# Norm and projection of the second layer in one stage, with the attention's buffers prepared inside it

## The chip, the core and the metric

One core of one Trainium2 chip runs the whole program. The metric is device time in microseconds (us). The core has five engines that run their own instruction streams and meet through semaphores: TensorE (PE; its weight loads are shown apart, as PEld), VectorE (DVE), ScalarE (ACT), GpSimd (POOL) and SyncE (SP), which here only issues DMAs and waits.

## What is computed

Two transformer layers on x of (4, 1024, 128): four sequences of 1024 tokens. The change lies in the attention of the second layer, ahead of its scores:

```
x = x + L0_attn(layernorm(x));  x = x + L0_ffn(layernorm(x))
x = x + L1_attn(layernorm(x));  x = x + L1_ffn(layernorm(x))

def L1_attn(x):                       # 16 heads of 8 columns
    q   = x @ wq                      # (128 -> 128)
    lat = x @ w_down                  # (128 -> 64)
    k, v = lat @ wk_up, lat @ wv_up   # (64 -> 128) each
    q, k = rope(q), rope(k)
    scores = where(page(key) <= page(query), q k^T / sqrt(8), min)   # pages of 32 tokens
    return (softmax(scores) @ v) @ wo
```

## The kernel before

The program is a row of stages. Each stage is one block of five instruction streams; `in_stage` (L2010) allocates its semaphores, and behind it clears them and lets all engines meet in a barrier. The residual x stays in SBUF, tokens on the partitions, as 32 tiles of 128 tokens. Three stages concern the change.

**Norm** (`layernorm`, L149, and `Norm`, L91). VectorE takes statistics of all 32 tiles (`bn_stats` L114, `bn_aggr` L118), ScalarE the standard deviation, VectorE the normalised x (L143). TensorE turns it to columns by transposes (L207), ScalarE copies it out of PSUM, and a split into two float32r parts is made beside it. All three go to `xt1` in DRAM.

**Projection** (`project1`, L719), a loop over the four sequences. SP loads five weights and the rotation table (1 MB) and reads the turned x of a sequence back from `xt1`. TensorE makes the latent (L790), then for queries (i = 0) and keys (i = 1) a plain and a partner product, then the values. VectorE rotates: plain times cosine (L844), partner times sine (L845), their sum (L848). The rotated matrix is split into three bf16 parts: ScalarE casts the high part (L823), VectorE subtracts it (rest, L850), ScalarE casts the rest to the middle part (L825), VectorE subtracts that into the low part (L853). SP stores three parts for queries and three for keys (`qk_parts`) and the values (`values`), of which each head has 32 columns (`V_COLS`): 8 of values, one of ones, the others zero. There is one buffer for the parts of a sequence, so SP (L777) waits until all its stores have landed before ScalarE may write the next high part (`part_free`).

**Attention** (`attention1`, L857), 16 units of a sequence and four heads (`QUAD`). Its preparation (L1174 to L1213): VectorE clears the rows 64 to 127 of the first pair of operand buffers (`a1_q0`, `a1_k0`), writes ones and the page mask; GpSimd clears two more pairs (L1189); SP issues, for each unit, 18 loads that stack the parts of q and k to 72 rows, and one load of values (`load_unit`, L956). TensorE finds the maxima of the scores (L1057, with the mask L1060), VectorE reduces them (L1118), and only then the scores themselves are made (L1029), exponentiated (L1012), masked by GpSimd (L992), and multiplied by the values (L1043): one matmul for each of four heads, whose outputs stand on rows h * V_COLS of one PSUM bank. The loads of a unit are issued as soon as the unit three before it has finished with its buffers. Behind the attention `project_out1` takes the heads (first row L1262).

Of the kernel before, what the change touches and what calls it, by code (L numbers as in the profile page):

```python
# [7 lines left out]
ACT = mybir.ActivationFunctionType  # L8
ALU = mybir.AluOpType
# [706 lines left out]
V_COLS = 32  # L716


def project1(nc, kit, sem, ident, xt_dram, wq_dram, wdown_dram, wk_dram, wv_dram, rope_dram, parts_dram, v_dram):  # L719

    with ExitStack() as ctx:
# [3 lines left out]
        wd = k.sb("p1_wd", [P, L])  # L729
        wk = k.sb("p1_wk", [L, 2, P])  # L730
        wv = k.sb("p1_wv", [L, P])
        rope = k.sb("p1_rope", [P, 2, SEQ])
        xt = k.sb("p1_xt", [P, 2 * SEQ])
        lat = k.sb("p1_lat", [L, SEQ])
        t_cos, t_sin = k.sb("p1_tcos", [P, SEQ]), k.sb("p1_tsin", [P, SEQ])
        rest = k.sb("p1_rest", [P, SEQ])
        part = [k.sb(f"p1_part{i}", [P, PARTS, SEQ], BF16) for i in range(2)]
        vp = k.sb("p1_v", [P, TILES, HEADS1, V_COLS])
        plain = k.ps("p1_plain", [P, SEQ])
        partner = k.ps("p1_partner", [P, SEQ])  # L740
        lat_ps = k.ps("p1_lat_ps", [L, SEQ])
        v_ps = k.ps("p1_v_ps", [P, SEQ])
        w_loaded, x_loaded, v_set = sem("p1_w_loaded"), sem("p1_x_loaded"), sem("p1_v_set")
        lat_done, lat_out, v_done, v_out = (sem(f"p1_{n}") for n in ("lat_done", "lat_out", "v_done", "v_out"))
        plain_done, cos_done, sin_done, rot_done = (sem(f"p1_{n}") for n in ("plain", "cos", "sin", "rot"))
        hi_done, rest_done, mid_done, lo_done = (sem(f"p1_{n}") for n in ("hi", "rest", "mid", "lo"))
        stored, x_free, part_free, v_free = (sem(f"p1_{n}") for n in ("stored", "x_free", "part_free", "v_free"))

        with nc.Block() as block:

            @block.sync
            def _(sp):
                for dst, src in ((wq, wq_dram), (wd, wdown_dram), (wk, wk_dram), (wv, wv_dram), (rope, rope_dram)):
                    sp.dma_start(dst[:], src).then_inc(w_loaded, 16)
                sp.sem_inc(part_free, 1)
                sp.sem_inc(plain_done, 1)
                sp.dma_start(xt[:, 0:SEQ], xt_dram[0, 0]).then_inc(x_loaded, 16)
                with sp.Fori(0, BATCH) as b:

                    kit.ge_apart(sp, plain_done, b * 2 + 1)  # L760
                    kit.ge_apart(sp, x_loaded, b * 16 + 16)
                    nxt = b + 1
                    sp.dma_start(xt[:, bass.ds((nxt & 1) * SEQ, SEQ)], of(xt_dram, nxt & (BATCH - 1))[0])\
                        .then_inc(x_loaded, 16)
                    for i in range(2):
                        sp.wait_ge(hi_done, b * 2 + i + 2)
                        sp.wait_ge(mid_done, b * 2 + i + 1)
                        kit.ge_apart(sp, lo_done, b * 2 + i + 2)
                        for a in range(PARTS):
                            dst = of(parts_dram, b)[i * PARTS + a]  # L770
                            sp.dma_start(dst, part[i][:, a, :]).then_inc(stored, 16)
                    sp.wait_ge(v_out, b + 2)
                    dst = of(v_dram, b)
                    for q in range(QUADS):
                        sp.dma_start(dst[q], vp[:, :, q * QUAD:(q + 1) * QUAD, :]).then_inc(stored, 16)
                    sp.wait_ge(stored, b * (16 * (2 * PARTS + QUADS)) + 16 * (2 * PARTS + QUADS))
                    sp.sem_inc(part_free, 1)  # L777
                sp.wait_ge(x_loaded, 16 * (BATCH + 1))

            @block.tensor  # L780
            def _(pe):
                pe.wait_ge(w_loaded, 16 * 5)
                with pe.Fori(0, BATCH) as b:
                    pe.wait_ge(x_loaded, b * 16 + 16)

                    def x_cols(half):
                        return xt[:, bass.ds((b & 1) * SEQ + half * HALF, HALF)]

                    for half in range(2):
                        mm = nc.tensor.matmul(lat_ps[:, half * HALF:(half + 1) * HALF], wd[:], x_cols(half),  # L790
                                              start=True, stop=True)
                    mm.then_inc(lat_done, 1)
                    for i in range(2):
                        pe.wait_ge(sin_done, b * 2 + i + 1)
                        if i == 1:
                            pe.wait_ge(lat_out, b + 1)
                        for to, which in ((plain, 0), (partner, 1)):
                            for half in range(2):
                                cols = slice(half * HALF, (half + 1) * HALF)
                                w_, x_ = (wq, x_cols(half)) if i == 0 else (wk, lat[:, cols])  # L800
                                mm = nc.tensor.matmul(to[:, cols], w_[:, which, :], x_, start=True, stop=True)
                        mm.then_inc(plain_done, 1)
                    pe.wait_ge(v_out, b + 1)
                    for t in range(TILES):
                        mm = nc.tensor.matmul(v_ps[:, t * P:(t + 1) * P], lat[:, t * P:(t + 1) * P], wv[:],
                                              start=True, stop=True)
                    mm.then_inc(v_done, 1)

            @block.scalar
            def _(act):  # L810
                act.wait_ge(v_set, 2)

                act.sem_inc(v_done, 1)
                act.sem_inc(v_out, 1)
                act.sem_inc(hi_done, 1)
                with act.Fori(0, BATCH) as b:
                    act.wait_ge(lat_done, b + 1)
                    act.wait_ge(v_done, b + 1)
                    nc.scalar.copy(lat[:], lat_ps[:]).then_inc(lat_out, 1)
                    act.wait_ge(part_free, b + 1)  # L820
                    for i in range(2):
                        act.wait_ge(rot_done, b * 2 + i + 1)
                        nc.scalar.copy(part[i][:, 0, :], t_cos[:]).then_inc(hi_done, 1)  # L823
                        act.wait_ge(rest_done, b * 2 + i + 1)
                        nc.scalar.copy(part[i][:, 1, :], rest[:]).then_inc(mid_done, 1)  # L825
                    act.wait_ge(v_done, b + 2)
                    nc.scalar.copy(vp[:, :, :, 0:DH1], v_ps[:].rearrange("p (t h d) -> p t h d", t=TILES, d=DH1))\
                        .then_inc(v_out, 1)

            @block.vector  # L830
            def _(dve):
# [6 lines left out]
                with dve.Fori(0, BATCH) as b:  # L838
                    for i in range(2):
# [14 lines left out]
                            .then_inc(lo_done, 1)  # L854


def attention1(nc, kit, sem, ident, parts_dram, v_dram, out, scale):  # L857

# [1270 lines left out]
```

## Time and profile before

| | us |
|---|---|
| median of three runs | 2326.09 (2317.63 to 2333.74) |
| the profiled execution | 2329.12 |
| its span in the trace | 2327.4 |

| engine | PE | PEld | DVE | ACT | POOL |
|---|---|---|---|---|---|
| busy share of the span | 78% | 48% | 61% | 52% | 21% |

The shares are means over stages with different limits. The page's picture of the span in 40 slices shows TensorE full in the first half (the first layer's attention), almost empty for some slices in the middle, full again in the second attention. 239.46 MB go through the DMA queues. Times in views are microseconds from the start of the span.

### The profile page before, as it was taken

The numbers are of one execution on the slowest core, as the hardware profiler recorded it, in microseconds if no ns is written. First come the engines' busy times: TensorE is split into PE (matmuls) and PEld (weight loads), VectorE is DVE, ScalarE is ACT, GpSimd is POOL, SyncE is SP. The second block draws the span as 40 slices with busy tenths as digits, with TensorE's granted clock in tenths as the row PEclk, the third lists the DMA queues.
The fourth block names the chain that finished last, engine by engine and source line by source line (L and its number), as shares of the span: only waits on it lengthen the run. The fifth ranks groups of instructions, "written<-read, shape, count | busy, mean of one in ns | idle before, by whom it ended". The sixth has DMA issues, their size and how long they took to land. (4 is left out here: it accounts for less than half of the span.)

```text
span 2327.4 us, 39770 instructions
## 1 busy us (share of the span) xinstructions
PE 1820.9 (78%) x11300; PEld 1119.8 (48%) x11300; DVE 1414.0 (61%) x2718; ACT 1201.5 (52%) x1688; POOL 498.4 (21%) x804
## 2 busy tenths in 40 slices
PE   1599999999999999534817449999999984508993
PEld 1366666666666666334813213433333334306993
DVE  4266776667776666632554458877788835304665
ACT  1478777778777777213512205655566662102441
POOL 0112111112111111124400011221222221371442
PEclk9999999999999999757956558999999996658996
DMA  4656666556666555311143523223322207010224
GB/s 165 146 141 157 158 157 155 141 141 155 158 157 157 140 142 132 109 35 54 54 146 126 184 71 60 55 42 55 57 45 54 55 3 162 28 51 21 60 61 128
DMA packets 158933, 239.46 MB, mean 103 GB/s; under 512 B 21691, under 2 KB 107932, under 8 KB 158205
## 3 DMA queue, kind: packets, MB, share of 16 engines
q1 hardware_dynamic: 148102, 222.90, 39.2%
q0 software_dynamic: 6592, 13.56, 1.7%
q10 hardware_dynamic: 4160, 2.10, 0.3%
q8 instruction: 31, 0.51, 0.1%
q14 instruction: 48, 0.39, 0.1%
HBM read 87.18 MB, written 50.17 MB: 59 GB/s over the span
## 5 line engine op out<-in xcount | busy, mean ns | idle before, releaser
L1012 ACT ACTIVATE a_p<-a_score 128x1024 f32<-128x1024 f32 (+3 forms) x384 | 300.9, 810 | 251.4 <-PE a_score L1029 247.6
L1118 DVE TENSOR_REDUCE a_mx<-a_misc 128x1 f32<-128x512 f32 (+3 forms) x768 | 376.7, 550 | 83.4 <-PE a_misc L1060 57.5
L438 ACT ACTIVATE a_p<-a_score 128x1024 f32<-128x1024 f32 (+3 forms) x384 | 290.7, 809 | 182.8 <-PE a_score L464 179.6
L1057 PE MATMUL a_misc<-a_k,a_q 72*128 72x512 bf16 (+3 forms) x768 | 252.6, 350 | 81.1 <-DMA a_v<-values 61.2
L464 PE MATMUL a_score<-a_q,a_kh 128*128 128x512 f32 (+3 forms) x768 | 274.6, 369 | 22.8 <-DMA a_q<-a_stage 19.3
L480 PE MATMUL a_out<-a_p,a_v 128*64 128x512 f32 (+3 forms) x1536 | 292.3, 502 | 0.0
L395 POOL TENSOR_SCALAR_AFFINE_SELECT a_p<-a_p 128x256 f32<-128x256 f32 x256 | 124.5, 516 | 720.2 <-ACT a_p L451 720.2
L451 ACT ACTIVATE a_p<-a_p 128x2560 f32<-128x2560 f32 (+1 forms) x128 | 274.6, 2146 | 1.1
L464 PE MATMUL a_score<-a_q,a_kl 128*128 128x512 f32 (+3 forms) x768 | 254.6, 348 | 0.0
L1029 PE MATMUL a_score<-a_q,a_k 128*128 128x512 bf16 (+3 forms) x768 | 234.0, 331 | 1.5 <-ACT a_p L1012 1.3
L610 DVE TENSOR_TENSOR a_part<-a_part,a_p 128x1024 f32<-128x1024 f32 (+3 forms) x256 | 224.2, 876 | 8.4 <-ACT a_p L451 1.8
L582 DVE TENSOR_TENSOR a_stage<-a_misc,a_stage 128x512 fp32r<-128x512 f32 x128 | 88.3, 692 | 203.9 <-ACT a_stage L409 203.8
L992 POOL TENSOR_SCALAR_AFFINE_SELECT a_p<-a_p 128x256 f32<-128x256 f32 x256 | 114.0, 448 | 447.5 <-ACT a_p L1012 446.6
L464 PEld LDWEIGHTS a_score<-a_q,a_kh 128*128 128x128 f32 x768 | 145.7, 190 | 132.9 <-issue 93.4
L1057 PEld LDWEIGHTS a_misc<-a_k,a_q 72*128 72x128 bf16 x768 | 75.9, 99 | 259.7 <-DVE a_mx L1118 162.3
L1043 PE MATMUL a_out<-a_p,a_v 128*32 128x512 f32 (+3 forms) x1536 | 166.2, 505 | 0.7 <-POOL a_p L992 0.7
L480 PEld LDWEIGHTS a_out<-a_p,a_v 128*64 128x64 f32 x1536 | 93.9, 137 | 138.3 <-issue 121.5
L464 PEld LDWEIGHTS a_score<-a_q,a_kl 128*128 128x128 f32 x768 | 146.2, 190 | 14.5
L1602 POOL DMA_INDIRECT f_y_entries<-e_ys,e_entry x110 | 110.7, 1006 | 182.8 <-ACT e_ys L1644 96.8
L616 DVE RECIPROCAL a_rsum<-a_misc 128x512 f32<-128x512 f32 x32 | 107.5, 3358 | 37.0 <-PE a_misc L525 37.0
L1060 PE MATMUL a_misc<-a_page_mask,a_identb 128*128 128x128 bf16 x512 | 117.4, 230 | 0.0
L1618 PE MATMUL e_h<-e_xst,e_wa 128*128 128x128 f32 x738 | 105.4, 283 | 7.0 <-issue 5.2
(205 smaller groups left out, 2796.2 us busy)
## 6 DMA issues: line engine op xcount, KB each, us to landing
a_kh<-a_stage SPq DMA_DIRECT2D x128, 256.0 KB
a_kl<-a_stage SPq DMA_DIRECT2D x128, 256.0 KB
a_q<-a_stage SPq DMA_DIRECT2D x128, 256.0 KB
a_xt<-xt SPq DMA_DIRECT2D x32, 512.0 KB
a_q<-qk_parts SPq DMA_DIRECT2D x144, 64.0 KB
a_k<-qk_parts SPq DMA_DIRECT2D x144, 64.0 KB
values<-p_v SPq DMA_DIRECT2D x16, 512.0 KB, 5.3
a_v<-values SPq DMA_DIRECT2D x16, 512.0 KB
```

Source lines behind the costliest of these rows:

```text
L395: last = nc.gpsimd.affine_select(out=blk, in_=blk, compare_op=ALU.is_ge, fill=0.0, base=0, pattern=[[0, 2], [1, P]], channel_multiplier=-1)
L438: nc.scalar.activation(chunk_of(prob[p], c), score_ps[:, c % 2, :, 0:width], ACT.Tanh, scale=scale / clamp).then_inc(tanh_done, 1)
L451: nc.scalar.activation(prob[p][:, a:at + 2 * width], prob[p][:, a:at + 2 * width], ACT.Exp, scale=clamp).then_inc(exp_done, 1)
L464: last = nc.tensor.matmul(score_ps[:, i % 2, h, 0:width], st[p][:, h, j * P:(j + 1) * P], q_st[p][:, h, q0:q0 + width], start=st is kh_st, ...
L480: mm = nc.tensor.matmul(out_ps[h * DH:(h + 1) * DH, half, HALF - width:HALF], v[p][:, j, h * DH:(h + 1) * DH], chunk_of(prob[p], i)[:, h, ...
L610: ins = nc.vector.tensor_tensor(part[:, :, cols], a, b, ALU.add)
L1012: nc.scalar.activation(prob[s % RING][:, :, 0:width], score_ps[:, s % 2, :, 0:width], ACT.Exp, scale=scale).then_inc(exp_done, 1)
L1029: mm = nc.tensor.matmul(score_ps[:, s % 2, h2, 0:width], k_st[b3][:, h, j * P:(j + 1) * P], q_st[b3][:, h, q0:q0 + width], start=True, sto ...
L1043: mm = nc.tensor.matmul(out_ps[h * V_COLS:(h + 1) * V_COLS, HALF - width:HALF], v_st[b3][:, j, h, :], prob[slot][:, h % 2, 0:width], start ...
L1057: mm = nc.tensor.matmul(misc[:, bank, 0:keys], q_st[bn][0:ROWS, h, t * P:(t + 1) * P], k_st[bn][0:ROWS, h, key0:key0 + keys], start=True, ...
L1060: mm = nc.tensor.matmul(misc[:, bank, keys - P:keys], identb[:], page_mask[:], start=False, stop=True)
L1118: nc.vector.tensor_reduce(m[c][:, h, t:t + 1], misc[:, bank, 0:keys], AX_X, ALU.max).then_inc(free, 1)
```

## The change

The two stages become one, `norm_project1`, written out for the four sequences without a loop. The turned x stays in SBUF, and `xt1`, its stores and its reading back go, as do the float32r parts. The buffers that outlive the stage (parts and values, doubled by sequence, and the attention's operand buffers, identity, page mask and ones) are held in a new class `Projected` around the stage and the attention; its semaphores are cleared behind the attention, with one more barrier. The split's first subtraction (rest) moves from VectorE to GpSimd. The down weights are doubled to 128 output columns, so that the latent stands twice, on rows 0 to 63 and 64 to 127; the plain product of the keys uses the one half, the partner product the other, and the values' tiles alternate. Rotation works in halves of 512 columns. GpSimd makes the clears, masks and ones at the start of the stage; SP issues the ones and the loads of units 0 and 1 between the stores of sequence 1 and those of sequence 2. Values have 16 columns a head in place of 32, but the outputs still start on rows h * 32 (`OUT_ROWS`), so VectorE clears the output bank once.

```diff
-V_COLS = 32
+V_COLS, OUT_ROWS = 16, 32
+class Projected:
...
+        self.part = [[kit.sb(f"p1_part{i}{par}", [P, PARTS, SEQ], BF16) for par in range(2)] for i in range(2)]
+        self.values = [kit.sb(f"p1_values{par}", [P, QUADS, TILES, QUAD, V_COLS]) for par in range(2)]
...
+    def load_rows(self, sp, parts_dram, v_dram, n, b3):     # the 19 DMAs of load_unit
...
+def norm_project1(nc, kit, sem, x, ident, eps, ..., parts_dram, v_dram, kept):
...
+            def _(sp):
+                for dst, frm in ((wd[:, 0, :], wdown_dram), (wd[:, 1, :], wdown_dram), (wq[:], wq_dram),
+                                 (wk[0:L, :], wk_dram[:, 0, :]), (wk[L:P, :], wk_dram[:, 1, :]),
+                                 (wv[0:L, :], wv_dram), (wv[L:P, :], wv_dram)):
+                    sp.dma_start(dst, frm).then_inc(w_loaded, 16)
+                sp.dma_start(rope[:], rope_dram).then_inc(rope_loaded, 16)
+                for b in range(BATCH):
+                    for i in range(2):
+                        for n, done in enumerate((hi_done, mid_done, lo_done)):
+                            sp.wait_ge(done, 2 * b + i + 1)
+                            sp.dma_start(parts_dram[b, i * PARTS + n], part[i][b % 2][:, n, :]).then_inc(kept.stored[b], 16)
+                        if i == 0:
+                            sp.wait_ge(v_out, QUADS * (b + 1))
...
+                    if b == 1:
...
+                        for st in kept.k_st:
+                            sp.dma_start(st[kept.ROWS:kept.ROWS + PARTS, :, :], kept.ones_rows[:]).then_inc(ones_loaded, 16)
+                        sp.wait_ge(kept.stored[0], 16 * kept.STORES)
+                        for n in range(2):
+                            kept.load_rows(sp, parts_dram, v_dram, n, n)
...
+            def _(pool):
...
+                for b in range(BATCH):
+                    for i in range(2):
+                        n = 2 * b + i
+                        pool.wait_ge(hi_done, n + 1)
+                        ge(pool, lo_done, n - 1)
+                        nc.gpsimd.tensor_tensor(rest[i][:], rot[i][:], part[i][b % 2][:, 0, :], ALU.subtract)\
+                            .then_inc(rest_done, 1)
...
+            def _(pe):
...
+                def rotated(b, i):
+                    for half in range(2):
...
+                        ge(pe, sin_done, n - 1)
+                        for to, which in ((plain, 0), (partner, 1)):
+                            if i == 0:
+                                w_, x_ = wq[:, which, :], xt[b % 2][:, cols]
+                            else:
+                                rows = slice(which * L, (which + 1) * L)
+                                w_, x_ = wk[rows, :], lat[b % 2][rows, cols]
+                            mm = nc.tensor.matmul(to[:, half, :], w_, x_, start=True, stop=True)
+                        mm.then_inc(projected, 1)
...
+                pe.wait_ge(w_loaded, 16 * W_LOADS)
+                turn(0)
+                for b in range(BATCH):
+                    latent(b)
+                    rotated(b, 0)
+                    value(b)
+                    if b + 1 < BATCH:
+                        turn(b + 1)
+                    rotated(b, 1)
...
@@ attention1
-                mm = nc.tensor.matmul(out_ps[h * V_COLS:(h + 1) * V_COLS, HALF - width:HALF],
+                mm = nc.tensor.matmul(out_ps[h * OUT_ROWS:h * OUT_ROWS + V_COLS, HALF - width:HALF],
...
+                for b in range(1, BATCH):
+                    sp.wait_ge(kept.stored[b], 16 * kept.STORES)
                 steps(sp, sp_step)
...
+                nc.vector.memset(out_ps[:], 0.0).then_inc(out_cleared, 1)
                 dve.sem_inc(rs_done, 1)
                 steps(dve, dve_step)
@@ transformer_kernel
-        in_stage(layernorm, "ln1", x, ident, eps, xt1)
-        in_stage(project1, ident, xt1, wq, w_down, wk_up, wv_up, rope, parts, values)
...
+            in_stage(norm_project1, x, ident, eps, wq, w_down, wk_up, wv_up, rope, parts, values, kept)
...
+            nc.clear_and_free_semaphores(kept.all_semaphores())
+            nc.all_engine_barrier()
```

VectorE's order in the loop over sequences, before, for queries and keys of one sequence (line, operation, output <- inputs, output shape):

```order
L844 TENSOR_TENSOR p1_tcos<-p1_plain,p1_rope 128x1024
L845 TENSOR_TENSOR p1_tsin<-p1_partner,p1_rope 128x1024
L848 TENSOR_TENSOR p1_tcos<-p1_tcos,p1_tsin 128x1024
L850 TENSOR_TENSOR p1_rest<-p1_tcos,p1_part0 128x1024
L853 TENSOR_TENSOR p1_part0<-p1_rest,p1_part0 128x1024
```

VectorE's order now, around the query rotation of sequence 1; `part10` is the keys' part buffer of sequence 0, `xn0` the normalised x of sequence 2, `mv1` the statistics of sequence 3:

```order
L968 RECIPROCAL p1_rstd0<-p1_std0 128x8
L972 TENSOR_SCALAR p1_xn0<-x,p1_mv0,p1_rstd0 128x128 x8
L986 TENSOR_TENSOR p1_rot0<-p1_plain,p1_rope 128x512
L989 TENSOR_TENSOR p1_tsin0<-p1_partner,p1_rope 128x512
L986 TENSOR_TENSOR p1_rot0<-p1_plain,p1_rope 128x512
L989 TENSOR_TENSOR p1_tsin1<-p1_partner,p1_rope 128x512
L996 TENSOR_TENSOR p1_rot0<-p1_rot0,p1_tsin0 128x512
L996 TENSOR_TENSOR p1_rot0<-p1_rot0,p1_tsin1 128x512
L977 TENSOR_TENSOR p1_part10<-p1_rest1,p1_part10 128x1024
L961 BN_STATS p1_stats1<-x 128x6 x8
L964 BN_AGGR p1_mv1<-p1_stats1 128x2 x8
```

The rest is gone from VectorE. The low part of a sequence's keys now stands behind the next sequence's query rotation, and the statistics stand behind that low part.

ScalarE's order now, in the same sequence; `part01` and `part11` are the queries' and keys' parts of sequence 1:

```order
L937 COPY p1_lat1<-p1_lat_ps 128x1024
L925 CAST p1_part01<-p1_rot0 128x1024
L944 COPY p1_values1<-p1_lat_ps 128x32x8 x4
L929 CAST p1_part10<-p1_rest1 128x1024
L919 COPY p1_xt0<-p1_turned 128x1024
L914 ACTIVATE p1_std1<-p1_mv1,eps 128x8
L929 CAST p1_part01<-p1_rest0 128x1024
L925 CAST p1_part11<-p1_rot1 128x1024
```

and before, in a sequence:

```order
L819 COPY p1_lat<-p1_lat_ps 64x1024
L822 ISA
L823 CAST p1_part0<-p1_tcos 128x1024
L825 CAST p1_part0<-p1_rest 128x1024
L822 REGISTER_ALU
L823 CAST p1_part1<-p1_tcos 128x1024
L825 CAST p1_part1<-p1_rest 128x1024
L826 REGISTER_ALU
L827 COPY p1_v<-p1_v_ps 128x128x8
```

The middle cast of a sequence's keys (`part10`, L929) stands behind the next sequence's high cast and its four value copies; before, it followed its own high cast.

GpSimd, before, at the start of the attention, and then now, at the start of the new stage (its rests behind it):

```order
L1189 MEMSET a_q 128x2048
L1189 MEMSET a_k 128x2048
L1189 MEMSET a_q 128x2048
L1189 MEMSET a_k 128x2048
L992 AFFINE_SELECT a_p<-a_p 128x2x128 x16
```

```order
L829 MEMSET p_values 128x2048 x2
L832 MEMSET p_values 128x128 x2
L833 MEMSET a_page_mask 128x128
L834 CAST a_identb<-ident 128x128
L837 MEMSET a_page_mask 32x96
L837 MEMSET a_page_mask 32x64
L837 MEMSET a_page_mask 32x32
L840 MEMSET a_q 64x2048 x3
L840 MEMSET a_k 64x2048 x3
L841 MEMSET a_ones_rows 3x4096
L851 TENSOR_TENSOR p_rest<-p_rot,p_part 128x1024 x8
```

All clears moved ahead by two stages and, with the masks, the ones and the rests, to one engine.

## Rows read from the trace of the kernel before

**Rows 1.** Windows: stretch and us; busy PE PEld DVE ACT POOL; granted clock; DMA; GB/s

```profile
1180.00:1221.50 41.50, 7.87 (x32) 6.27 (x32) 24.98 (x82) 8.03 (x9) 0.00 (x0) 0.50 0.38 152
1221.50:1341.50 120.00, 70.22 (x144) 32.95 (x144) 51.90 (x42) 24.09 (x24) 0.00 (x0) 0.61 0.47 155
1341.50:1367.00 25.50, 0.00 (x0) 0.00 (x0) 7.49 (x8) 1.28 (x1) 7.12 (x4) 0.50 0.34 78
1367.00:1395.00 28.00, 25.10 (x92) 8.47 (x92) 25.42 (x57) 0.00 (x0) 0.00 (x0) 0.50 0.16 54
```

**Rows 2.** Timeline at the seams: start, us, engine, line, operation, [idle before <- releaser]

```profile
1181.51 1.65 DVE L114 BATCH_NORM_STATS2 ln_stats<-x 128x6 f32 x8 [1.35 <-PEq L2019]
...
1183.30 0.64 DVE L118 BATCH_NORM_AGGREGATE ln_mv<-ln_stats 128x2 f32<-128x6 f32 x8
...
1197.58 1.97 PE L207 MATMUL ln_turned<-ident,ln_xn 128*128 128x128 f32 x8 [35.61 <-DVE ln_xn L143]
...
1221.54 0.35 SPq L754 DMA_DIRECT2D p_wq<-in_wq  x1
...
1231.27 3.40 PE L790 MATMUL p_lat_ps<-p_xt,p_wd 128*64 x4 [18.24 <-DMA p_xt<-xt]
...
1341.91 1.80 POOL L1189 MEMSET a_q<- 128x2048 f32 x1 [178.38 <-POOLq L2019]
...
1351.64 3.50 SPq L968 DMA_DIRECT2D a_q<-qk_parts  x9
...
1367.19 0.26 PE L1057 MATMUL a_misc<-a_k,a_q 72*128 72x128 bf16 x1 [50.37 <-DMA a_v<-values]
...
1914.20 0.69 DVE L1262 COPY po_here<-heads 128x1024 f32<-128x1024 f32 x1 [0.90 <-PEq L2019]
```

**Rows 3.** Timeline of sequence 1's queries in the projection

```profile
1261.28 1.23 DVE L848 TENSOR_TENSOR p_tcos<-p_tcos,p_tsin 128x1024 f32<-128x1024 f32 x1
...
1267.77 1.04 ACT L823 CAST p_part<-p_tcos 128x1024 bf16<-128x1024 f32 x1 [10.71 <-SPq L777]
...
1268.85 1.23 DVE L850 TENSOR_TENSOR p_rest<-p_tcos,p_part 128x1024 f32<-128x1024 f32 x1 [6.34 <-ACT p_part L823]
...
1271.19 1.23 DVE L853 TENSOR_TENSOR p_part<-p_rest,p_part 128x1024 bf16<-128x1024 f32 x1 [1.11 <-ACT p_part L825]
```

**Rows 4.** Groups by line and shape: busy us, mean ns, idle before and its releaser

```profile
L582 DVE TENSOR_TENSOR a_stage<-a_misc,a_stage 128x512 fp32r<-128x512 f32 x128 | 88.3, 692 | 203.9 <-ACT a_stage L409 203.8
...
L608 DVE COPY a_part<-a_p 128x256 f32<-128x256 f32 x32 | 9.1, 286 | 0.0
...
L438 ACT ACTIVATE a_p<-a_score 128x256 f32<-128x256 f32 x64 | 24.2, 378 | 0.0
...
L385 POOL TENSOR_TENSOR a_wl<-a_w,a_wh 128x256 fp32r<-128x256 f32 x32 | 23.6, 737 | 5.3 <-POOL a_wh L383 4.8
...
L1540 POOL TENSOR_TENSOR f_xn_all<-f_xn_all,f_shift 128x32 f32<-128x32 f32 x1 | 0.3, 271 | 1.4 <-DMA f_x_rows<-f_xn_all,f_rows_of 1.4
```

**Rows 5.** Windows in the projection, columns as in group 1

```profile
1251.40:1255.00 3.60, 3.60 (x6) 0.82 (x5) 1.66 (x2) 1.84 (x2) 0.00 (x0) 0.54 0.00 0
1255.00:1258.60 3.60, 3.60 (x8) 1.37 (x8) 1.23 (x1) 2.06 (x3) 0.00 (x0) 1.00 0.27 101
1261.30:1271.60 10.30, 10.29 (x24) 5.95 (x24) 2.85 (x3) 2.09 (x2) 0.00 (x0) 0.51 0.69 215
```

**Rows 6.** Timeline at the start of the second layer's expert stage

```profile
1937.62 7.73 POOL L1974 MEMSET f_blank<- 128x9159 f32 x1 [27.12 <-POOLq L2019]
...
1940.98 4.40 DVE L121 COPY g_mv_all<-g_mv 128x16 f32 x1 [0.51 <-DVE g_mv L118]
...
1948.63 0.18 DVE L121 COPY g_mv_all<-g_mv 128x16 f32 x1 [0.25 <-DVE g_mv L118]
```

**Rows 7.** Waits in the second attention: us in total, times, longest

```profile
PE a_misc L1057 <- DMA a_v<-values: 10.8, 7, 4.4
```

**Rows 8.** Timeline in the second attention, a group of probability-value matmuls

```profile
1605.72 1.07 PE L1043 MATMUL a_out<-a_p,a_v 128*32 128x512 f32 x8
```

More of the change, by code:

```diff
@@ L737, in project1 @@
[L737 to L744, printed above, removed]
@@ L780, in _, with turn @@
             @block.tensor
             def _(pe):
[L782 to L787, printed above, removed]
+                def turn(b):
+                    pe.wait_ge(xn_done, TILES * (b + 1))
+                    ge(pe, xt_done, b)
+                    for t in range(TILES):
+                        mm = nc.tensor.transpose(turned[:, t * P:(t + 1) * P], xn[b % 2][:, t, :], ident[:])
+                    mm.then_inc(turn_done, 1)
@@ new lines, in value @@
+                def value(b):
+                    pe.wait_ge(lat_out, b + 1)
+                    for t in range(TILES // 2):
+                        for half in range(2):
+                            tile = half * (TILES // 2) + t
+                            rows = slice(half * L, (half + 1) * L)
+                            mm = nc.tensor.matmul(lat_ps[:, tile * P:(tile + 1) * P], lat[b % 2][rows, tile * P:(tile + 1) * P],
+                                                  wv[rows, :], start=True, stop=True)
+                    mm.then_inc(v_done, 1)
@@ L817, in _ @@
+                turned_out(0)
+                deviation(1)
+                for b in range(BATCH):
                     act.wait_ge(lat_done, b + 1)
+                    ge(act, projected, 4 * (b - 2) + 4)
+                    nc.scalar.copy(lat[b % 2][:], lat_ps[:]).then_inc(lat_out, 1)
+                    high(b, 0)
                     act.wait_ge(v_done, b + 1)
[L819 to L825, printed above, removed]
@@ L826, in _ @@
[L826 to L828 removed]
+                    if b == 0:
+                        act.wait_ge(v_set, 4)
+                    for q in range(QUADS):
+                        got = lat_ps[:].rearrange("p (t q h d) -> p q t h d", t=TILES, q=QUADS, d=DH1)[:, q]
+                        nc.scalar.copy(values[b % 2][:, q, :, :, 0:DH1], got).then_inc(v_out, 1)
@@ new lines, in _ @@
+                statistics(0)
+                normed(0)
+                statistics(1)
+                dve.wait_ge(rope_loaded, 16)
+                for b in range(BATCH):
+                    if b + 1 < BATCH:
+                        normed(b + 1)
+                    rotate(b, 0)
+                    if b > 0:
+                        low(b - 1, 1)
+                    if b + 2 < BATCH:
+                        statistics(b + 2)
+                    rotate(b, 1)
+                    low(b, 0)
```

284 lines of the change are left out of this document (161 added, 123 removed).

## The prediction

> **What bounds the kernel now.** I read the stretches first [rows 1]: between the end of the first layer and the attention of the second, three stages follow each other behind barriers, 41.5 us of norm, 120 us of projection and 25.5 us in which the attention prepares itself. No engine fills any of them: VectorE, the busiest in the norm, works 25.0 of 41.5 us; TensorE 70.2 of the projection's 120; in the last 25.5 us no matmul runs at all. So this part is bound by waits, and the seams in the order of time [rows 2] give its length: from the first statistics at 1181.51 to the first score-maximum matmul at 1367.19 are 185.7 us. From there on the attention is dense (TensorE and VectorE both busy 25 of the next 28 us), and the change leaves its loops almost as they are. The forecast is therefore the new length of these 185.7 us, plus two small terms behind it.
>
> Why the projection waits, the rows of one sequence show [rows 3]: the rotated queries are ready at 1262.5 (1261.28 + 1.23), but the cast to the high part starts at 1267.77, after ScalarE sat idle 10.71 us for SP, which lets no sequence begin before every store of the one before has landed. Behind it the high, rest, middle and low parts run strictly in turn.
>
> **What goes.** The three float32r stores of every sequence and the read back, the barrier between norm and projection, the wait for landed stores (part and values are now doubled), and most of the 25.5 us: clearing, masks and the loads of units 0 and 1 move into the stage. All of that is replaced by one stage, whose length I build on VectorE's new order, t = 0 at the first statistics.
>
> **Prices.** Statistics of a sequence: 1.65 + 0.64, with a gap 2.4 us [rows 2]. Rotation: six instructions of 512 columns at 0.69 [rows 4], 4.0 with the overlap of neighbours. Low: 1.23 [rows 3]. ScalarE's casts 1.05 each [rows 3]; its value copy is now four of 256 elements, 0.378 each [rows 4], 1.4 in a row. The scaling (eight tensor_scalar of 128 columns) has no row: at most the eight bn_stats' 1.65 [rows 2], at least eight times half of the 0.286 of a 256-column copy, 1.1 [rows 4]; I take 1.65, the shape being the same 128 columns, and with its reciprocal 1.9. The rest moves to GpSimd, which ran no 1024-column subtraction: 256 columns took 0.737 and 32 took 0.271 [rows 4], so 2.08 ns a column and 2.3 us; the lower bound is VectorE's own 1.23 [rows 3], the upper, twice the estimate, 4.6.
>
> **Lead-in.** TensorE waits for seven small weight loads; before, five loads and the first sequence were there 9.7 us after the first issue (1221.54 to 1231.27 [rows 2]), the 1 MB table among them, so some 7 us. Then eight transposes 2.0 [rows 2], ScalarE's copy 1.0, the latent 3.6 at a granted clock of 0.54, nearly the 1.2 GHz level, and half of a rotation's 3.7 at 1.00, the 2.4 GHz level [rows 5]: the first cosine at t = 15.5. VectorE has by then twice 2.4 + 1.9 and two short waits for ScalarE, about 10, so it is not late even if it loses two GpSimd memsets of 1.8 [rows 2]. The second half comes 1.9 later, and the first rotation ends at t = 20.2.
>
> **From rotation to rotation** (ends of the query rotation of each sequence):
> - to the second: statistics 2.4, key rotation 4.0, low 1.2, scaling 1.9, 1.3 lost to the rest on GpSimd (below), rotation 4.0: 14.8, t = 35.0.
> - to the third: here a new wait comes in. The low part of the keys of the sequence before stands on VectorE right behind the rotation, and its middle cast stands on ScalarE behind the high cast of that rotation and the four value copies: 1.05 + 1.4 + 1.05 and gaps, 3.8 us in which VectorE has nothing. Queued behind it are statistics, the key rotation, low, scaling and the next rotation. 3.8 + 1.2 + 2.4 + 4.0 + 1.2 + 1.9 + 1.3 + 4.0 = 19.8, t = 54.8.
> - to the fourth: no statistics or scaling left: 14.2, t = 69.0.
> - the end: 3.8 + 1.2 + 4.0, then the last keys in strict turn, high 1.05, rest 2.3, middle 1.05, low 1.23 and gaps, 5.9: t = 83.9.
>
> **Covers.** GpSimd's preparation (eight memsets of 1.8, one of twice that, small ones: 19.5 us) ends near t = 20, before its first rest is wanted; without that cover the lead-in would grow by what is over. ScalarE has about 8 us of work in a sequence. TensorE has, by [rows 5], 3.6 + 3.7 for latent and queries, 10.3 for keys and values at 0.51, 2.0 for the transposes: 19.6, as long as the longest step. But keys and values are now two 64-row halves of the array; side by side they are half of that, 14.5; apart they are not. SP: ones and 38 loads follow the low part of the second sequence's keys (t = 60) and take about 16 us at 0.36 (the whole of both loads lay between 1351.64 and 1367.19 [rows 2]); then seven stores wait behind them, ready since t = 70, out by t = 80. Unit 0 has landed by t = 78.
>
> **Behind the stage.** Last store issued 0.6, barrier 1.3 (the idle before the first statistics [rows 2]), clearing of the output bank and first matmul 1.1: the first score matmul stands at t = 86.9 instead of 185.7, 98.8 less. The extra barrier behind the attention takes back 1.1 (0.90 before po_here [rows 2], and the clearing). Values are loaded with 16 instead of 32 columns, 256 KB less at the end of each unit's load. TensorE waited 10.8 us for these loads in all, seven times [rows 7]; 256 KB at 155 to 215 GB/s [rows 1, 5] are 1.2 to 1.7 us, so between 0 and 7 come back; I take 3, since VectorE is hardly less busy there. Sum 98.8 - 1.1 + 3 = 100.7. From the profiled execution's 2329.1 that is 2228; that execution lies 3 us over the median of the runs shown.
>
> **GpSimd and VectorE in each other's way.** A VectorE copy of 16 columns that takes 0.18 us took 4.40 and ended at 1945.38, when GpSimd's memset did (1937.62 + 7.73) [rows 6]. The scaling runs in just such company now, against memsets at the start and the rest later (1.3 above: GpSimd's 2.3 less the low part that runs beside its start). The Trainium skill, page "SBUF — State Buffer", section "Who interferes with whom", says that a copy or tensor_scalar in a two-port mode and any GpSimd instruction exclude each other for whole instructions, and two-input VectorE instructions exclude GpSimd's reads; the trace agrees for the copy. By that rule the eight scalings of 0.2 us stand in one queue with memsets of 1.8, which speaks against this change: the sum stays where it is if the two take turns, and is that of the first rival if they don't.
>
> **Rivals.**
> - *GpSimd keeps the way until its preparation is done.* Its memsets stand back to back, and if each takes its turn ahead of the waiting scaling, the first scaling ends at t = 21 and the first cosine comes at 21 + 2.0 + 1.0 + 3.6 + 1.9 = 29.5, 14 later: 2242. For it: the 4.40 us [rows 6]; against: that memset was the only one, with no other queued behind it, and with turns taken the cost lies inside the lead-in's slack of 5.
> - *TensorE paces the sequences.* The 64-row matmuls ran at a granted 0.51 though TensorE was busy without a gap, while full-array ones just before got 1.00 [rows 5]. If that stays and the halves don't run side by side, 19.6 plus waits for VectorE paces the two short steps as well, about 10 more: 2238.
> - *No exclusion, scaling at 1.1, TensorE always ahead:* 2.6 + 4 x 0.8 and some of the lead-in, 7 less: 2221.
> - *The move does not take:* unit 0's rows land late because 10 MB of stores share the queue. Its load took 15.5 us alone [rows 2]; at double that it ends at t = 93, 6 late: 2235.
> - *Slower:* each probability-value group is four matmuls, one per head, on four column strips; eight records fit in 1.07 us [rows 8]. Sixteen columns in a strip of 32 have no row here. If the strips then ran one after another, a group would take some 1.7 more, 192 groups 330: 2555. It decides (over 1% slower) from 124 / 192 = 0.65 us a group. Against it: the outputs still start on rows 0, 32, 64 and 96.
>
> **How the numbers follow.** Chances: forecast 0.50, GpSimd first 0.14, TensorE 0.14, no exclusion 0.12, late rows 0.06, strips apart 0.02, a smaller form of it that eats the gain (within 1%) 0.02. The range goes from the no-exclusion case less the other 4 of the loads and the scatter (runs of before spread by 8 us to either side), 2209, to GpSimd first with the 3 of the loads not given back and the same scatter, 2253. Runs of this kernel tell about 1%, 23 us, from no change; every case but the last two lies over 3% below, so faster 0.96, same 0.02, slower 0.02.
>
> **What would show it.** Right: from first statistics to first score maximum 82 to 92 us; key low parts preceded by about 3.8 us of idle on VectorE, put down to ScalarE's middle cast, in the last three sequences; rests of 2.3 us on GpSimd; no wait for a_v ahead of the first score matmul; the attention's length within 7 us of before. Wrong: scalings stretched over GpSimd's memsets to t = 20, TensorE rather than ScalarE ahead of the cosines, a rest over 4 us, or probability-value groups longer than 1.1 us.

## The result and the profile after

The changed kernel takes 2230.16 us (median of ten runs, 2224.28 to 2239.03), the kernel before 2325.92 (ten runs): a ratio of 0.9597 with a 95% interval of 0.957 to 0.9623. The forecast was 2228. By place, from the two profiled executions (2329.12 and 2232.83 us):

| stretch | before | after | difference | forecast |
|---|---|---|---|---|
| start to first statistics | 1181.5 | 1178.7 | -2.8 | 0 |
| first statistics to first score maximum | 185.7 | 97.5 | -88.2 | -98.8 |
| attention, to the first row of the output projection | 547.0 | 543.7 | -3.3 | -1.9 |
| the rest of the span | 413.2 | 411.0 | -2.2 | 0 |

So the total was met, but the stage, on which the forecast rests, missed by 10.6 us; better stretches elsewhere made up 6.4. The windows of the new stage, cut at the end of the first sequence's scalings, the ends of the query rotations of the four sequences, the last low part and the first score maximum (columns as in [rows 1]):

```profile
1178.70:1194.50 15.80, 0.00 (x0) 0.00 (x0) 15.33 (x33) 0.30 (x1) 15.52 (x16) 0.50 0.26 87
1194.50:1207.40 12.90, 11.69 (x46) 6.56 (x48) 6.97 (x25) 2.22 (x3) 3.44 (x1) 0.74 0.00 1
1207.40:1221.80 14.40, 11.35 (x52) 5.02 (x48) 14.36 (x38) 6.25 (x10) 4.26 (x2) 1.00 0.39 146
1221.80:1240.60 18.80, 13.07 (x44) 5.74 (x44) 15.61 (x39) 7.19 (x11) 4.25 (x2) 0.77 0.37 141
1240.60:1254.30 13.70, 10.55 (x40) 4.36 (x36) 9.72 (x14) 6.90 (x10) 4.25 (x2) 0.82 0.32 90
1254.30:1267.90 13.60, 0.30 (x2) 0.00 (x0) 7.20 (x10) 6.21 (x9) 4.24 (x2) 0.68 0.76 227
1267.90:1276.20 8.30, 0.00 (x0) 0.00 (x0) 0.47 (x1) 0.66 (x1) 0.00 (x0) 0.50 1.05 404
```

In the first VectorE counts as busy for 15.3 of 15.8 us, and TensorE has no instruction; in the last nothing works but the DMA engines, all busy, at 404 GB/s. Both are what the forecast did not have. The timeline has the first of them (the second line is the eighth of the eight scalings, by itself):

```profile
1181.53 12.93 DVE L972 TENSOR_SCALAR p_xn<-x,p_mv,p_rstd 128x128 f32<-128x128 f32 x8
...
1183.79 10.67 DVE L972 TENSOR_SCALAR p_xn<-x,p_mv,p_rstd 128x128 f32<-128x128 f32 x1
...
1183.82 5.32 POOL L840 MEMSET a_q<- 64x2048 f32 x3
...
1189.09 5.29 POOL L840 MEMSET a_k<- 64x2048 f32 x3
1194.43 3.50 POOL L841 MEMSET a_ones_rows<- 3x4096 bf16 x1
...
1194.61 1.94 PE L861 MATMUL p_turned<-ident,p_xn 128*128 128x128 f32 x8 [34.76 <-DVE p_xn L972]
...
1198.14 2.14 DVE L972 TENSOR_SCALAR p_xn<-x,p_mv,p_rstd 128x128 f32<-128x128 f32 x8
...
1203.17 0.69 DVE L986 TENSOR_TENSOR p_rot<-p_plain,p_rope 128x512 f32<-128x512 f32 x1 [2.89 <-PE p_partner L885]
```

The eighth scaling begins with the first of GpSimd's six clears and ends with the last; eight alone (sequence 1) take 2.14. The first cosine stands at t = 24.4 (15.5 was forecast), t counting from the first statistics at 1178.74. Further on the steps come as forecast:

```profile
1214.20 2.13 POOL L851 TENSOR_TENSOR p_rest<-p_rot,p_part 128x1024 f32<-128x1024 f32 x1 [3.43 <-ACT p_part L925]
1214.33 3.88 DVE L972 TENSOR_SCALAR p_xn<-x,p_mv,p_rstd 128x128 f32<-128x128 f32 x8
...
1224.94 1.23 DVE L977 TENSOR_TENSOR p_part<-p_rest,p_part 128x1024 bf16<-128x1024 f32 x1 [3.15 <-ACT p_part L929]
...
1252.71 0.59 PE L885 MATMUL p_plain<-p_lat,p_wk 64*128 64x512 f32 x1
1252.72 0.19 PEld L885 LDWEIGHTS p_partner<-p_lat,p_wk 64*128 64x128 f32 x1
1252.72 0.59 PE L885 MATMUL p_partner<-p_lat,p_wk 64*128 64x512 f32 x1
```

The rest takes 2.13, a scaling beside it loses 1.74, the keys' low part waits 3.15 for ScalarE, and the two 64-row halves run in the same 0.59 us. SP's queue at the end, and the first score maximum:

```profile
1261.61 1.45 SPq L811 DMA_DIRECT2D qk_parts<-p_part  x3
...
1263.10 0.46 SPq L814 DMA_DIRECT2D values<-p_values  x1
...
1263.60 6.25 SPq L811 DMA_DIRECT2D qk_parts<-p_part  x6
...
1266.67 1.23 DVE L977 TENSOR_TENSOR p_part<-p_rest,p_part 128x1024 bf16<-128x1024 f32 x1 [3.25 <-ACT p_part L929]
1269.89 0.64 SPq L814 DMA_DIRECT2D values<-p_values  x1
1270.57 3.92 SPq L811 DMA_DIRECT2D qk_parts<-p_part  x3
...
1276.27 0.29 PE L1198 MATMUL a_misc<-a_k,a_q 72*128 72x128 bf16 x1 [21.67 <-DVE a_out L1335]
```

Sequence 2's query parts were ready at 1249.7 and leave at 1261.6, behind the loads; from 1263.6 on a store takes about 1 us to issue, while the DMA engines are full, and the last is out at 1274.5, 6.6 us after the last low part. In the attention, these rows answer to [rows 7] and [rows 8]: the waits for the values shrink from 10.8 us to 9.2 only, and a group of eight records takes 1.05 us, no longer than before.

```profile
PE a_misc L1198 <- DMA a_v<-values: 9.2, 8, 2.2
```

```profile
1806.14 1.05 PE L1184 MATMUL a_out<-a_p,a_v 128*16 128x512 f32 x8
```

### The profile page after: what moved, and what is told of

Its sections match the earlier page's. It is cut to its first block and busy times, and to the rows that moved or that the text cites. A ratio compares the mean times of both kernels' runs of the same rounds, so it can differ in the third digit from the quotient of the medians.

```text
span 2231.0 us, 39420 instructions
## 1 busy us (share of the span) xinstructions
PE 1781.5 (80%) x11300; PEld 1094.3 (49%) x11300; DVE 1400.5 (63%) x2744; ACT 1197.4 (54%) x1699; POOL 525.5 (24%) x824
## 5 line engine op out<-in xcount | busy, mean ns | idle before, releaser
L1184 PE MATMUL a_out<-a_p,a_v 128*16 128x512 f32 (+3 forms) x1536 | 162.3, 494 | 0.7 <-POOL a_p L1133 0.7
L464 PEld LDWEIGHTS a_score<-a_q,a_kl 128*128 128x128 f32 x768 | 146.5, 191 | 14.4
L1726 POOL DMA_INDIRECT f_y_entries<-e_ys,e_entry x110 | 110.1, 1001 | 181.8 <-ACT e_ys L1768 91.3
```

The costliest lines, as they stand in the source:

```text
L464: last = nc.tensor.matmul(score_ps[:, i % 2, h, 0:width], st[p][:, h, j * P:(j + 1) * P], q_st[p][:, h, q0:q0 + width], start=st is kh_st, ...
L1184: mm = nc.tensor.matmul(out_ps[h * OUT_ROWS:h * OUT_ROWS + V_COLS, HALF - width:HALF], v_st[b3][:, j, h, :], prob[slot][:, h % 2, 0:width] ...
```

## The experiments

All edits are to the changed kernel. Times are us from the first statistics (attention: from the first score maximum to the output projection), from one profiled execution each.

| kernel | first rotation | last low part | score maximum | attention |
|---|---|---|---|---|
| changed kernel | 28.6 | 89.2 | 97.5 | 543.7 |
| the same again | 28.6 | 89.1 | 97.8 | 539.6 |
| preparation later, spread | 18.4 | 79.7 | 88.9 | 546.8 |
| middle cast first | 28.6 | 80.1 | 91.3 | 544.4 |
| unit 0's loads early | 28.3 | 88.8 | 90.9 | 542.0 |
| preparation back | 18.3 | 78.8 | 105.5 | 536.2 |
| rest on VectorE | 28.9 | 92.0 | 99.7 | 542.5 |
| 32 value columns | 27.5 | 87.0 | 103.7 | 547.1 |
| combined | 19.4 | 72.4 | 86.9 | 547.7 |
| clears apart | 23.6 | 83.8 | 93.1 | 542.5 |
| best | 18.1 | 69.5 | 71.7 | 537.6 |
| changed kernel behind the probe | 29.7 | 89.2 | 108.2 | 534.0 |

The last row is a warning. The probe (next) is a stage far ahead, and the changed stage runs behind it without an edit: its last low part stands where it did, but the score maximum comes 10.7 us later.

```profile
1322.78 12.21 SPq L811 DMA_DIRECT2D qk_parts<-p_part  x6
...
1341.84 0.29 PE L1198 MATMUL a_misc<-a_k,a_q 72*128 72x128 bf16 x1 [32.43 <-DVE a_out L1335]
```

```profile
1322.79:1341.80 19.01, 0.00 (x0) 0.00 (x0) 0.49 (x2) 0.69 (x1) 0.00 (x0) 0.50 0.84 247
```

Six stores took 12.21 us to issue there and 6.25 in the changed kernel; between the last low part and the score maximum the DMA engines moved 247 GB/s instead of 404. Why is not known. So a last low part is firm (89.2, 89.1, 89.2), but where the stores queue, a score maximum read from one execution is not firm to some us.

**Probe.** A stage of its own on scratch buffers runs pairs of GpSimd's instructions and VectorE's:

```diff
+        CASES = [((), (scaled,) * TILES),
+                 ((set_full,) * 3, (scaled,) * TILES), ((set_half,) * 3, (scaled,) * TILES), ((set_rows,), (scaled,) * TILES),
+                 ((less,) * 3, (scaled,) * TILES), ((set_full,) * 3, (stat,) * TILES), ((set_half,) * 3, (less_v,) * 4),
+                 ((less,) * 3, (less_v,) * 4)]
```

> The changed kernel with one more stage ahead of it, on scratch buffers, that measures how VectorE's scalings of 128 columns (tensor_scalar) and GpSimd's instructions stand beside each other: eight scalings alone; beside three memsets of 128x2048; beside three of 64x2048 on partitions 64 to 127; beside one of 3x4096 bf16; beside three 1024-column subtractions on GpSimd; then statistics, and two-input subtractions on VectorE, beside GpSimd's. In the changed kernel seven scalings took 0.33 each and the eighth 10.67, as long as six memsets. Theory A (GpSimd keeps the way as long as its instructions stand back to back): in every case with several GpSimd instructions one scaling lasts until the last of them has ended, 5 us and more, and eight take over 5 us; alone they take 1.7 to 2.2. Theory B (only the clears of 64 partitions do that, since two scalings in the changed kernel ran beside a memset of 128x2048 in 0.43 and less): over 5 us beside the 64-partition memsets alone, 2 to 3 us in the other cases. Statistics and two-input subtractions: no longer than alone by theory B, and by A stretched for GpSimd's subtractions at most.

```profile
21.30 2.14 DVE L2151 TENSOR_SCALAR pr_dst<-pr_src,pr_sc 128x128 f32<-128x128 f32 x8
...
23.56 5.58 POOL L2139 MEMSET pr_big<- 128x2048 f32 x3 [21.92 <-DVE pr_dst L2151]
23.99 5.80 DVE L2151 TENSOR_SCALAR pr_dst<-pr_src,pr_sc 128x128 f32<-128x128 f32 x8
29.85 5.58 POOL L2142 MEMSET pr_half<- 64x2048 f32 x3 [0.71 <-DVE pr_dst L2151]
...
30.43 5.67 DVE L2151 TENSOR_SCALAR pr_dst<-pr_src,pr_sc 128x128 f32<-128x128 f32 x8
...
49.12 5.30 POOL L2139 MEMSET pr_big<- 128x2048 f32 x3 [1.42 <-DVE pr_dst L2151]
49.16 2.16 DVE L2154 BATCH_NORM_STATS2 pr_st<-pr_src 128x6 f32<-128x128 f32 x10
...
54.97 4.63 DVE L2157 TENSOR_TENSOR pr_e<-pr_a,pr_b 128x1024 f32<-128x1024 f32 x4
...
59.98 8.24 POOL L2148 TENSOR_TENSOR pr_c<-pr_a,pr_b 128x1024 f32<-128x1024 f32 x3
60.39 10.04 DVE L2157 TENSOR_TENSOR pr_e<-pr_a,pr_b 128x1024 f32<-128x1024 f32 x4
```

Theory B falls: memsets of all 128 partitions hold scalings up just as the others do, so eight last as long as GpSimd's three. Theory A fell in one point: one or two scalings passed between each two memsets, here, and none waited for all. The changed stage behind the probe had one scaling of 10.68 us again. Statistics are not slowed, nor are two-input subtractions by memsets; by GpSimd's own subtractions they are, and both get slower.

**Preparation later.**

```diff
+                pool.wait_ge(xn_done, 2 * TILES)
                 for par in range(2):
                     nc.gpsimd.memset(values[par][:], 0.0).then_inc(v_set, 1)
...
+                    if b in (1, 2):
+                        pool.wait_ge(rest_done, 2 * b)
+                        pool.wait_ge(xn_done, (b + 2) * TILES)
+                        for st in (kept.q_st, kept.k_st)[b - 1]:
+                            nc.gpsimd.memset(st[64:P, :, :].bitcast(F32), 0.0).then_inc(cleared, 1)
```

> GpSimd's preparation waits until VectorE's first two scalings are done, and its six clears stand in two groups of three behind the rests of sequence 0 and of sequence 1, each after the next scaling. Theory (the clears keep VectorE's first scaling, and with it the whole chain, 8.4 us late): the first cosine comes at 15 to 17 us after the first statistics instead of 24.4, the first query rotation ends at 20 to 21 instead of 28.6, and the first score-maximum matmul stands at 88 to 90 instead of 97.5. Rival (the weights or the clock hold the first cosine back anyway): the first cosine at 22 us or later and the score maximum at 95 or later.

The first cosine came at 14.2 and the rotation ended at 18.4, 1 to 2 us earlier than expected, the score maximum at 88.9; the rival falls. GpSimd's preparation made the lead-in late. This edit moves all of it; that it was the clears, the next experiment and "preparation back" show, where the clearing of the value buffers stays at the start.

**Clears apart.**

```diff
+                for n, st in enumerate(kept.q_st + kept.k_st):
                     nc.gpsimd.memset(st[64:P, :, :].bitcast(F32), 0.0).then_inc(cleared, 1)
+                    pool.wait_ge(cleared, n + 1)
```

> The changed kernel with one edit: GpSimd waits for the end of each of its six clears before it starts the next, so that they no longer stand back to back (5.3 us for three, without a gap). In the probe one or two scalings passed between each two memsets; in the changed kernel one scaling waited for all six, 10.67 us. Theory (what holds VectorE is that the next clear has begun before the waiting scaling gets its turn): the eighth scaling of sequence 0 lasts 2 us instead of 10.67, the scalings of sequence 1 pass one or two at a time between the other clears, the first query rotation ends at 19 to 22 us after the first statistics (28.6 in the changed kernel), the score maximum stands at 89 to 92 (97.5). Rival (a scaling that meets the clears waits for all of them, gap or not): 10 us again, and rotation and score maximum within 1 us of the changed kernel's.

```profile
1177.59 4.20 DVE L973 TENSOR_SCALAR p_xn<-x,p_mv,p_rstd 128x128 f32<-128x128 f32 x8
...
1179.87 5.55 POOL L840 MEMSET a_q<- 64x2048 f32 x3
```

Eight scalings took 4.20 instead of 12.93 and the rival falls: here a gap of less than 0.1 us between clears (5.55 us for three of 1.80, 5.32 before) let a waiting scaling through. Those of sequence 1 still took 9.34, so rotation (23.6) and score maximum (93.1) came 1 to 2 us later than expected, and the rotation 5.2 later than with the preparation out of the way (18.4): taking turns is not free.

**Middle cast first.**

```diff
+                    if b > 0:
+                        middle(b - 1, 1)
                     high(b, 0)
...
-                    if b > 0:
-                        middle(b - 1, 1)
```

> ScalarE's middle cast of a sequence's keys is put ahead of the high cast of the next sequence's queries; nothing else. Theory (VectorE's chain of rotations carries the stage, and the 3.15 us of idle ahead of the keys' low part, in each of the last three sequences, is its one removable wait): the idle goes, from rotation to rotation 11.5 to 12.5 us instead of 13.7 to 18.8 for the later two steps, the last low part ends 9 us earlier (at 80 instead of 89.2 us after the first statistics). The end of SP's stores comes only 5 to 7 us earlier, so the first score maximum at 90 to 93 instead of 97.5. Rival (another wait takes its place at once, for TensorE or for the rests on GpSimd): the last low part at 86 or later.

As the theory has it: the 3.15 us of idle are gone, the last low part comes 9.1 us earlier and the score maximum 6.3; the rest of the gain is left standing in SP's queue. The two later steps from rotation to rotation took 15.6 and 11.1 us, where 11.5 to 12.5 was expected of both.

**Unit 0's loads early.**

```diff
                         if i == 0:
...
+                            if b == 1:
...
+                                kept.load_rows(sp, parts_dram, v_dram, 0, 0)
                     if b == 1:
+                        kept.load_rows(sp, parts_dram, v_dram, 1, 1)
```

> SP issues the ones and the 19 loads of unit 0 ahead of the stores of sequence 1's keys, where it waited about 10 us for their middle part; unit 1's loads stay behind them. Theory (the end of the stage is SP's queue: stores of sequences 2 and 3 stand behind 38 loads, ready up to 12 us before they are issued, and then leave at about 400 GB/s): the last store is issued 5 to 7 us earlier, 1 to 2 us behind the last low part (which stays at 88 to 90 us after the first statistics), and the first score maximum comes at 91 to 93 instead of 97.5. Rival (the stores themselves, 4.4 MB at the end, take that long however they are ordered): the score maximum at 96 or later.

Last low part within 0.4 us, score maximum 6.6 us earlier. SP was done with the last store at 89.1, 0.3 us behind the low part that it carries, so nothing queued any more, with the same stores: the end of the stage was the order in SP's queue, not the volume of the stores.

**Preparation back.**

```diff
@@ norm_project1: no masks, ones, clears and unit loads
@@ attention1
+                sp.wait_ge(ones_made, 1)
+                for i in range(BUFS):
+                    sp.wait_ge(cleared[i], 2)
+                    sp.dma_start(k_st[i][ROWS:ROWS + PARTS, :, :], kept.ones_rows[:]).then_inc(ones_loaded, 16)
+                    if i < 2:
+                        load_unit(sp, i, i, None)
```

> The preparation is undone: clears, masks, ones and the loads of units 0 and 1 stand at the start of the attention again, on VectorE, GpSimd and SP as before the change; the fused stage stays, with GpSimd's clearing of the value buffers and the rests. It tells what the preparation is worth, and that the clears caused the late lead-in. Theory: the first query rotation ends 18 to 20 us after the first statistics (28.6 in the changed kernel), the last low part at 79 to 81 (89.2), the stores leave behind it without a queue, and the attention's own start takes the 25 us of before again: first score maximum at 106 to 110 us (97.5). So the preparation is worth about 10 us where it stands, and about 25 where nothing is delayed by it. Rival (the lead-in is late for another reason): rotation at 26 or later and the score maximum at 114 or later.

The score maximum comes 8.0 us later, just under the expected range, the last low part 10.4 earlier, and the rotation ends at 18.3: the rival falls. So of the stage's 88.2 us the fusion brings 80 and the preparation, as placed, 8; the 8 is one execution against another, and smaller than the 10.7 by which the stores alone moved the score maximum behind the probe.

**Rest on VectorE.**

```diff
-                        nc.gpsimd.tensor_tensor(rest[i][:], rot[i][:], part[i][b % 2][:, 0, :], ALU.subtract)\
+                    nc.vector.tensor_tensor(rest[i][:], rot[i][:], part[i][b % 2][:, 0, :], ALU.subtract)\
```

> The rest goes back from GpSimd to VectorE, placed so that its cast has long been done (the queries' behind the low part and the statistics that follow the rotation, the keys' ahead of the next rotation). Theory (VectorE's order carries the stage): eight rests of 1.23 us come on it, 9.8; two scalings of 3.88 fall to 2.14 since GpSimd is silent, 3.5 back; the last rest takes 1.23 instead of 2.12. The last low part comes 4 to 7 us later, at 93 to 96 us after the first statistics instead of 89.2, and the first score maximum at 100 to 104 instead of 97.5. Rival (GpSimd's rest, not VectorE, sets the pace): the last low part at 87 or earlier.

Same sign, half the size or less: the last low part comes 2.8 us later (4 to 7 expected), the score maximum 2.1. The move to GpSimd is worth 2 to 3 us of the stage.

**32 value columns.**

```diff
-V_COLS, OUT_ROWS = 16, 32
+V_COLS, OUT_ROWS = 32, 32
```

> Values keep 32 columns a head as before the change: stores of 2 MB a sequence instead of 1 MB, 512 KB instead of 256 at the end of each unit's load, weight loads of 32 columns, and GpSimd's clearing of the value buffers takes twice as long. Theory: from the first score maximum to the first row of the output projection 546 to 549 us instead of 543.7, with the waits for the value loads back at 10 us or more; and at the end of the stage 2 MB more in the pile of stores, the score maximum 2 to 6 us later (99 to 104 after the first statistics), more if the longer clears also hold the first scaling. Rival (the smaller loads are hidden): the attention within 1 us of 543.7.

**The same again, and the kernel before again**, for the scatter.

> The changed kernel once more, without an edit, for what changes from execution to execution. The stage of norm and projection is the same to 0.5 us (score maximum 97 to 98 us after the first statistics). The attention, from there to the first row of the output projection, took 536 to 548 us in kernels that leave it untouched; if its waits for loads and the clock after them vary by chance, it differs here from the 543.7 of the first profile by some us in either direction; if the order of the stage ahead sets it, it is 543 to 544.5 again.

> The kernel before once more, without an edit: how its stages vary from execution to execution, as those of the changed kernel did. From the first statistics to the first score maximum 185 to 186.5 us again, since the stage's waits are fixed ones. The attention (score maximum to the first row of the output projection): 547.0 in the first profile, 547.1 with 32-column values in the changed kernel, 536.2 to 547.7 (ten executions) with 16 columns. If the narrower values give some 3 us back on the average, it is 543 to 550 here; if the differences are chance alone, as likely 538 to 543 as above.

With 32 columns the score maximum came at 103.7 (99 to 104 expected). The attention took 547.1 us with them, and 555.1 in the kernel before again, over both expected ranges; its stage took 183.7 (185 to 186.5 expected). So 547.0, 547.1 and 555.1 stand against 534.0 (the probe's) to 547.7 in eleven executions with 16 columns, mean 541.5. The narrower values likely give some us, but the changed kernel scatters by 4 us (543.7 and 539.6, with 9.2 and 3.5 us of waits for the values) and the kernel before by 8, so how many stays open.

**Combined, and best.** Preparation later, middle cast first and unit 0's loads early together, with the clears and the loads of ones spread further; then the tail mended:

```diff
@@ best against combined
                     if b == 1:
-                        load(1)
-                with_ones(2)
+                        with_ones(1)
+                        with_ones(2)
@@ attention1
+                kept.load_rows(sp, parts_dram, v_dram, 1, 1)
                 for b in range(1, BATCH):
```

> The three edits together: GpSimd starts after the second scaling, with the value buffers, the masks and unit 0's clears; ones and one clear follow the rests of sequence 0, the other three clears those of sequence 1; ScalarE's middle cast stands ahead of the next high cast; SP loads unit 0 ahead of sequence 1's keys, unit 1 behind them. Theory (three separate delays, each measured alone at 6.0 to 8.6 us): first rotation at 18.4 us after the first statistics, last low part at 69 to 72 instead of 89.2, first score maximum at 72 to 77 instead of 97.5, so 21 to 25 us off the time of the changed kernel: 2205 to 2210. Rival (what one edit frees another wait takes, above all the stores, which then leave in a shorter time): the score maximum at 82 or later, 2215 or more.

> The combined kernel with SP's tail mended: the ones of buffers 1 and 2 are loaded behind sequence 1's keys (buffer 2's load stood last in the combined kernel, behind 5 MB of stores, and SP waited for it to land), and the loads of unit 1 stand at the start of the attention, so that the stores of sequence 2 leave 8 us earlier. Theory (the 14.5 us between the last low part and the first score maximum in the combined kernel were SP's queue): the last low part at 71 to 73 us after the first statistics, the first score maximum at 74 to 79 instead of 86.9, the time 8 to 12 us below the combined kernel's, 2204 to 2210, and below the changed kernel's by 20 to 26. Rival (the stores of two sequences cannot leave faster, whatever stands among them): the score maximum at 83 or later; or unit 1's rows come too late, and TensorE waits over 3 us for them 30 us into the attention.

The combined kernel's last low part came at 72.4 (69 to 72 expected), the score maximum 10 us late, and its time was 2216.59 us: the rival. Its last DMA was the load of ones for buffer 2, whose landing SP waits for, behind the stores:

```profile
1249.24 4.01 SPq L822 DMA_DIRECT2D qk_parts<-p_part  x3
1253.36 0.68 SPq L811 DMA_DIRECT2D a_k<-a_ones_rows  x1
```

From the end of that issue to the score maximum pass 9.9 us; in the changed kernel, whose ones were issued 27 us ahead of its last store, 1.8 pass from that store. With that load earlier and unit 1 moved out, the score maximum stands 2.1 us behind the last low part, earlier than expected (71.7 against 74 to 79). No run separates the two edits; by the 9.9 us the load of ones had most of it. The best kernel takes 2205.46 us (six runs), 0.9496 of before (0.9466 to 0.9526), beside 2226.79 for the changed kernel on the same chip.

## Why the prediction was right, and where not

- **Total: right, in part by luck.** 2230.16 against 2228, inside 2209 to 2253, by two misses of opposite sign: 10.6 us in the stage, 6.4 back elsewhere, 5.0 of them in stretches that the change does not touch. The first statistics stood at 1181.5 and 1175.6 in two executions of the kernel before, and the rest of the span was 413.2 and 411.7, so those 5.0 lie within the scatter; and the median lies 2.7 under the profiled execution. The prediction's own sign of being right, 82 to 92 us to the first score maximum, failed with 97.5. Its stage missed by three terms: 8.4 + 5.4 - 3.2, as follows.
- **Lead-in: wrong by 8.4.** The step that failed is "it is not late even if it loses two GpSimd memsets of 1.8": it lost six, 10.67, and the scalings ended at t = 15.7. The first rival's mechanism is what happened, at 8.4 instead of 14, since only the clears, not the whole preparation, stood in the way. Nor does the slack of 5 cover turns taken: with the clears apart the scalings took turns, and the rotation ended at 23.6. With nothing in the way 18.4 was measured where 20.2 was forecast.
- **Rotations: right in kind, forecast 3.2 too long in sum.** 14.4, 18.8, 13.7 and 13.6 to the last low part, forecast 14.8, 19.8, 14.2 and 14.9. The new wait is 3.15 where 3.8 was forecast, and the middle cast's place is its cause.
- **Behind the stage: wrong by 5.4.** The seven stores "out by t = 80" were out at 88.4, and the last store, forecast 0.6 us behind the last low part, at 95.8, 6.6 behind it. Loads and stores were priced by issue time alone; twelve stores of 256 KB and two of 1 MB, all behind 1261.6, take 13.1 us at 400 GB/s. With the loads of unit 0 ahead, the queue was gone.
- **TensorE** did not pace: the halves run side by side. **No exclusion** falls with the probe. **The loads** of unit 0 were not late. **Strips:** 1.05 for eight records, 1.07 before. **Extra barrier:** 0.4 (1.28 against 0.90 [rows 2]), 1.1 forecast.
- **Values:** 3 us forecast; the sign is likely, the size open.

## What to carry to other kernels

Work that moves under another stage is free only where it shares nothing with that stage's critical engine: here GpSimd's clears stopped VectorE's scalings, and cost 10.2 us of the lead-in until they stood behind them. In one in-order DMA queue, put prefetches where the queue waits anyway, and never a load whose landing is waited for behind a pile of stores. Check a forecast by its terms: this total was right while two of its terms were off by 8.4 and 5.4. And before a difference of a few us is read from one execution, see what the same stage does in another: 97.5, 97.8 and 108.2 here.

## What was unexpected in the hardware

In the changed kernel a VectorE scaling that met GpSimd memsets without a gap waited for all of them (10.67 us for six), with 32 value columns two scalings for four of them (1187.47 to 1194.6), while in the probe one or two passed between each two; what sets the difference was not found. The Trainium skill, page "SBUF — State Buffer", section "Who interferes with whom", says that the first to issue holds the shared ports for its whole instruction, and the other blocks; the probe agrees, with 5.80 for scalings of 2.14. The 10.67 us of the changed kernel are six such instructions, of 1.80, and not one.
